# Two graph attention blocks on one core: the elu of the first block's heads gets its sum by an adding DMA and one more ScalarE pass, and the second block's row sums are made in column tiles

### What does this kernel compute?

```python
def gat_layer(x, src, dst, W, a_src, a_dst, b, heads, d_out):
    h = (x @ W).reshape(N, heads, d_out)
    e = leaky_relu((h * a_src).sum(-1)[src] + (h * a_dst).sum(-1)[dst], 0.2)
    ex = exp(e - segment_max(e, dst)[dst])
    z = segment_sum(ex, dst)
    return segment_sum(h[src] * (ex / z[dst])[:, :, None], dst) + b
def block(x):
    h = elu(gat_layer(x, ..., W1, heads, d_out))   # concatenated heads
    return layernorm(x + gat_layer(h, ..., W2, 1, 768))
x = block_0(x)    # 8 heads of 96
x = block_1(x)    # 4 heads of 512
```

### What was edited?

- The elu of heads 0 to 5 of block one: before, exp(v + b) and relu(v + b) on ScalarE, then min(exp, 1) + relu on VectorE. Now e = relu(-(v + b)), e = exp(-e), v = relu(v + b) on ScalarE, and v + e by an adding DMA on GpSimd's queue. VectorE has a `nop` that waits for the DMA in the place of the sum.
- In these heads ScalarE puts the pieces of 1/z out between the first three exponentials instead of ahead of them.
- The load of `p_b` waits for all adding DMAs of the head before, and not only for those of the first head.
- z of block two: four products of 32 output columns (widths 375, 375, 250, 250) that write partitions 0, 32, 64 and 96 of PSUM, in place of three products of 128 output columns (500, 375, 375). Out of PSUM in two passes instead of three, and turned by three matmuls instead of ten transposes.
- Pieces of the last weight matrix are split and stored one step sooner (the third pair beside the first head's features).

```diff
@@ constants @@
+    Z_PARTS = [(0, 375), (375, 375), (750, 250), (1000, 250)]
+    Z_COL = {c // P + i: 4 * i + j for j, (c, w) in enumerate(Z_PARTS) for i in range(w // P)}
...
-        LATE_AT = [LATE[i + 2] if i + 2 < KB else range(0) for i in range(KB)]
+        LATE_AT = [LATE[i + 3] if i + 3 < KB else range(0) for i in range(KB)]
...
+        def z_rows_in(n):
+            return 3 * min(n, HA) + 2 * max(n - HA, 0)
@@ gpsimd, per head g @@
+                if 1 <= g < HA - 1:
+                    v, e = elu_in(g - 1, 2)
+                    pool.wait_ge(e_done, g)
+                    pool.dma_start(v[0:CA], e[0:CA], accum_op=ALU.add).then_inc(elu_added, 16)
@@ sync, row_of_m @@
-                    added(sp, 1)
+                    added(sp, min(g, HA))
...
+            late_io(LATE[2])
@@ tensor @@
-            def turn_z(n, row):
-
-                pe.wait_ge(zi_done, 3 * (n + 1))
+            def turn_z(n):
+
+                pe.wait_ge(zi_done, z_rows_in(n + 1))
...
+                if n < HA:
+                    for t in range(T):
+                        last = nc.tensor.transpose(PS[0:P, 7, 2 * P + t:2 * P + t + 1], zb[CA:CA + 1, t * P:(t + 1) * P],
+                                                   ident[CA:CA + 1, CA:CA + 1])
+                else:
+                    for i in range(3):
+                        parts = len([w for _, w in Z_PARTS if w > i * P])
+                        last = nc.tensor.matmul(PS[0:P, 7, 2 * P + 4 * i:2 * P + 4 * i + parts],
+                                                zb[0:32 * parts, i * P:(i + 1) * P],
+                                                ident[0:32 * parts, 0:32 * parts:32], start=True, stop=True)
...
                 if c1 < 0:
                     pe.wait_ge(lo_done, HL[G1 + k] * T + t + 1)
-                    terms = [(ones[0:P, :], 0), (ones[0:P, :], 1)]
-                else:
-                    hs = [hh[0:P, k % 2, l, t, c1 * 128:(c1 + 1) * 128] for l in range(2)]
-                    terms = [(hs[0], 0), (hs[0], 1), (hs[1], 0)]
+                    for l in range(2):
+                        for j, (c, w) in enumerate(Z_PARTS):
+                            last = nc.tensor.matmul(PS[32 * j:32 * j + 32, bank, 0:w], ones[0:P, 0:32],
+                                                    ahl[0:P, l, t, c:c + w], start=t == 0 and l == 0,
+                                                    stop=t == T - 1 and l == 1)
+                    if t == T - 1:
+                        last.then_inc(z_done, 1)
+                    return
+                hs = [hh[0:P, k % 2, l, t, c1 * 128:(c1 + 1) * 128] for l in range(2)]
+                terms = [(hs[0], 0), (hs[0], 1), (hs[1], 0)]
@@ scalar @@
+            def elu_parts(n):
+
+                v, e = elu_in(n, 2)
+                act.wait_ge(v_done, n + 1)
+                if n == 0:
+                    act.wait_ge(nb1_done, 1)
+                nc.scalar.activation(e[0:CA], v[0:CA], ACT.Relu, bias=nb1[0:CA, n:n + 1], scale=-1.0).then_inc(neg_done, 1)
+                act.wait_ge(neg_done, n + 1)
+                nc.scalar.activation(e[0:CA], e[0:CA], ACT.Exp, scale=-1.0).then_inc(exp_v_done, 1)
+                elu_relu(n, CA, n, 2)
+
             def elu_high(n, width, at):
-                act.wait_ge(u_done, n + 1)
+                if n < HA - 2:
+                    act.wait_ge(elu_added, 16 * (n + 1))
+                else:
+                    act.wait_ge(u_done, n + 1)
...
                 if g >= 1:
                     act.wait_ge(a_used, T * g)
                     sums_out(slice(CA, CA + 1), 3 * ((g - 1) % 2))
-                    z_out(g - 1, CA, range(3))
                 for t in range(3):
                     exp(t)
+                    if g >= 1:
+                        z_out(g - 1, CA, [t])
...
                 if g >= 1:
-                    elu_exp(g - 1, CA, g - 1, 2)
-                    elu_relu(g - 1, CA, g - 1, 2)
+                    elu_parts(g - 1)
...
-                if i in (3, 7):
+                if i in (3, 7, 11):
                     split_jobs(LATE[i // 4])
...
                 act.wait_ge(z_done, k + 1)
-                sums_out(slice(0, 1), 3 * (5 * k % 2))
+                for parts, c, w in ((128, 0, 250), (64, 250, 125)):
+                    nc.scalar.activation(zb[0:parts, c:c + w], PS[0:parts, 3 * (5 * k % 2), c:c + w], ACT.Identity,
+                                         bias=eps_c[0:parts, 1:2]).then_inc(zi_done, 1)
@@ vector @@
+            dve.wait_ge(b_in, 32)
+            nc.vector.tensor_scalar(nb1[0:CA], b1[0:CA, 0:HA], -1.0, None, ALU.mult).then_inc(nb1_done, 1)
...
-                    if t == 5:
-                        elu_sum(g - 1, CA, 2)
                     if t == 7:
+                        dve.wait_ge(elu_added, 16 * g)
+                        nc.vector.nop().then_inc(u_done, 1)
                         low_of_head(g - 1)
...
-                if t == 4:
-                    split_jobs(LATE[1])
+                if t in (4, 6):
+                    split_jobs(LATE[t // 2 - 1])
```

More of the change, by code:

```diff
@@ L97, in gnn_kernel @@
         ones = sb("ones", [128, 128], F16)
+        nb1 = sb("nb1", [128, HA], F32)
         bigc = sb("bigc", [128, 1], F32)
@@ L243, in gnn_kernel @@
         relu_done = sem("relu_done")
+        neg_done = sem("neg_done")
+        nb1_done = sem("nb1_done")
+        elu_added = sem("elu_added")
         add_done = [sem(f"add_done{i}") for i in range(3)]
@@ L406, in stored_y, with elu_in @@
             return [16 * len(range(i, n % T, 4)) + 16 * (n // T) * len(range(i, T, 4)) for i in range(4)]
+        def z_rows_in(n):
+            return 3 * min(n, HA) + 2 * max(n - HA, 0)
+        def elu_in(n, at):
+            return (wf[:, 0:N], wf[:, N:2 * N]) if n == ELU_W else (ring[:, at, :], ring[:, at + 1, :])
         def pieces():
@@ L861, in z_step @@
                 if t == 1:
-                    turn_z(n, CA)
+                    turn_z(n)
                 if 4 <= t < 7:
@@ L886, in turn_z @@
                     pe.wait_ge(mt_used, rows(n + 1))
-                for t in range(T):
-                    last = nc.tensor.transpose(PS[0:P, 7, 2 * P + t:2 * P + t + 1], zb[row:row + 1, t * P:(t + 1) * P],
-                                               ident[row:row + 1, row:row + 1])
+                if n < HA:
[8 more added lines that the diff above has]
+                                                ident[0:32 * parts, 0:32 * parts:32], start=True, stop=True)
                 last.then_inc(zt_done, 1)
@@ L899, in spread_z @@
                 for t in range(c // P, (c + w) // P):
-                    last = nc.tensor.matmul(PS[:, 6, t * P - c:(t + 1) * P - c], rz[0:P, t:t + 1].to_broadcast([P, 128]),
+                    u = t if n < HA else Z_COL[t]
+                    last = nc.tensor.matmul(PS[:, 6, t * P - c:(t + 1) * P - c], rz[0:P, u:u + 1].to_broadcast([P, 128]),
                                             ident[0:P, 0:P], start=True, stop=True)
@@ L913, in _ @@
                 if 1 <= g < HA - 1:
-                    turn_z(g - 1, CA)
+                    turn_z(g - 1)
                     for q in range(3):
@@ L1037, in chunk @@
                     if (p - 2) % 5 == 0:
-                        pe.wait_ge(zi_done, 3 * (HA + (p - 2) // 5 + 1))
+                        pe.wait_ge(zi_done, z_rows_in(HA + (p - 2) // 5 + 1))
                     else:
@@ L1053, in chunk @@
                 if t == T - 1:
-                    last.then_inc(z_done if c1 < 0 else chunk_done, 1)
+                    last.then_inc(chunk_done, 1)
             turn_y(T - 2)
@@ L1094, in _ @@
                         if (c1 == 1 and t == 2) if joint else (c1 == 0 and t == 7):
-                            turn_z(HA + k, 0)
+                            turn_z(HA + k)
                         if c1 == 1 and (5 <= t < 8 if joint else 1 <= t < 4):
@@ L1131, in a_free @@
                     eng.wait_ge(chunk_done, CC * (g - G1))
-        def elu_in(n, at):
-            return (wf[:, 0:N], wf[:, N:2 * N]) if n == ELU_W else (ring[:, at, :], ring[:, at + 1, :])
         def out_free(eng, n):
```

### Where does the old version spend its time?

How to read it: one execution, slowest core, us unless ns; L and a number is a source line. 1 busy time by engine, 2 the same in 40 slices (tenths; PEclk the granted TensorE clock), 3 DMA queues, 4 the chain that set the end, 5 groups by cost and what they waited for, 6 DMA issues and landing times.

```text
span 1715.2 us, 21115 instructions
## 1 busy us (share of the span) xinstructions
PE 1454.4 (85%) x7670; PEld 1003.1 (58%) x7670; DVE 1166.6 (68%) x1764; ACT 623.2 (36%) x776; POOL 123.5 (7%) x199
## 2 busy tenths in 40 slices
PE   6889864777766889789899989999997899998897
PEld 3567653444433458668767545555553457886686
DVE  7788968889888847897447465865867531115884
ACT  3245334566656631151114224534534430000510
POOL 6000001111101100000001000000000010000010
PEclk9999986878778889899999999999998999999899
DMA  3145305677767835204333219268245374110032
GB/s 99 48 117 196 113 32 84 150 158 156 154 144 142 184 104 158 80 17 128 94 108 95 76 70 129 81 109 118 88 68 79 71 116 173 45 61 22 1 118 72
DMA packets 104222, 174.06 MB, mean 101 GB/s; under 512 B 55057, under 2 KB 72265, under 8 KB 101640
## 3 DMA queue, kind: packets, MB, share of 16 engines
q1 hardware_dynamic: 86952, 86.33, 22.5%
q0 software_dynamic: 17184, 86.55, 20.6%
HBM read 130.60 MB, written 38.50 MB: 99 GB/s over the span
## 4 chain that ended last, share of the span: by engine, by line
PE 53%; DVE 19%; DMA 12%; ACT 9%; issue 6%; DVEq 1%; POOL 0%; ACTq 0%; POOLq 0%; SPq 0%
PE PS L768 15%; PE PS L970 9%; PE PS L771 8%; PE PS L1049 7%; DMA pool_buf<-p_rows 5%; DVE ring L1601 5%; DMA h1s<-hl_out 4%; PE PS L809 4%; PE PS L900 3%; DVE ring L1661 2%; PE PS L847 2%; DVE ring L1651 2%; ACT pool_buf L1324 2%; ACT pool_buf L1312 2%; PE PS L876 1%
## 5 line engine op out<-in xcount | busy, mean ns | idle before, releaser
L1049 PE MATMUL PS<-areg,hreg 125*128 125x375 f16 (+1 forms) x1440 | 266.9, 343 | 10.2 <-DVE pool_buf L1688 8.5
L876 PE MATMUL PS<-areg,hreg 125*128 125x375 f32 (+1 forms) x480 | 199.6, 573 | 51.2 <-DVE areg L1736 51.2
L970 PE MATMUL PS<-hreg,areg 125*125 125x385 f16 (+1 forms) x1200 | 209.0, 335 | 14.2 <-ACT areg L1223 13.0
L1049 PEld LDWEIGHTS PS<-areg,hreg 125*128 125x128 f16 x1440 | 141.3, 99 | 127.7 <-DVE pool_buf L1688 8.9
L970 PEld LDWEIGHTS PS<-hreg,areg 125*125 125x125 f16 x1200 | 166.2, 140 | 55.6 <-issue 13.3
L876 PEld LDWEIGHTS PS<-areg,hreg 125*128 125x128 f32 x480 | 97.8, 211 | 146.7 <-issue 72.5
L1789 DVE CUSTOM_DVE_ANT_0 pool_buf<-PS,pool_buf 125x768 bf16<-125x768 f32 x40 | 36.7, 956 | 135.6 <-ACT hreg L1376 115.1
L809 PE MATMUL PS<-areg 128*125 x528 | 109.9, 352 | 17.3 <-issue 9.8
L768 PE MATMUL PS<-pool_buf 128*125 128x512 f16 x360 | 116.7, 394 | 9.1 <-DVE hreg L1864 7.7
L1216 ACT ACTIVATE ring<-ring,al_low 125x1250 f32<-125x1250 f32 x60 | 80.2, 1337 | 105.1 <-DVE ring L1651 104.8
L1525 DVE TENSOR_SCALAR areg<-areg,p_b 128x1250 f16 x176 | 96.0, 589 | 25.9 <-PE PS L809 16.7
(11 more groups left out here) (201 smaller groups left out, 2313.8 us busy)
## 6 DMA issues: line engine op xcount, KB each, us to landing
pool_buf<-p_rows POOLq DMA_DIRECT2D x39, 610.4 KB, 9.4
pool_buf<-x1t POOLq DMA_DIRECT2D x38, 375.0 KB, 3.3
p_b<-p_rows SPq DMA_DIRECT2D x10, 1250.0 KB, 10.7
hreg<-in_L_gnn_W SPq DMA_DIRECT2D x48, 256.0 KB, 4.9
h1s<-hl_out SPq DMA_DIRECT2D x28, 312.5 KB, 7.9
ring<-h1s POOLq DMA_DIRECT2D x10, 875.0 KB, 4.7
pool_buf<-in_L_gnn_W SPq DMA_DIRECT2D x32, 192.0 KB, 7.0
w2b_s<-pool_buf SPq DMA_DIRECT2D x32, 192.0 KB, 7.5
```

Source lines behind the costliest of these rows:

```text
L876: last = nc.tensor.matmul(PS[:, bank + q, 0:w], h0[0:P, t, g, :], a32[0:P, t, c:c + w], start=t == 0, stop=t == T - 1)
L970: last = nc.tensor.matmul(PS[0:P, b + i, 0:w], ahl[0:P, la, t, d * P:(d + 1) * P], hl2[0:P, lh, t, c:c + w], start=begin and la + lh == 0, ...
L1049: last = nc.tensor.matmul(PS[:, bank + q, 0:w], lhs, ahl[0:P, l, t, c:c + w], start=t == 0 and i == 0, stop=t == T - 1 and i == len(terms) ...
```

### What were the times without the change?

| what | value |
|---|---|
| time, median of 3 (range) | 1711.6 us (1710.37 to 1712.03) |
| the profiled execution's own time | 1717.04 us |
| its span in the profile | 1715.2 us |
| PE busy | 1454.4 us (85%) |
| DVE busy | 1166.6 us (68%) |
| ACT busy | 623.2 us (36%) |
| POOL busy | 123.5 us (7%) |
| chain that ended last, by engine | PE 53%, DVE 19%, DMA 12%, ACT 9%, issue 6% |
| DMA pool_buf<-p_rows (the adding DMAs) | 5% of the chain |
| DMA h1s<-hl_out | 4% of the chain |

### What was predicted before the run?

Block one's heads were taken as bound by the late adding DMA, then the elu chain; block two by TensorE, later VectorE. 11 + 17 + 4 = 32 us, cut to 28, gave 1684 us, range 1664 to 1705.

### Faster or slower?

The kernel now needs 0.74% less time.

The kernel after takes 1697.45 us (median; 1696.92 to 1701.4) beside 1710.98 us for the kernel before on the same chip: a ratio of 0.9926, 95% interval 0.9908 to 0.9943. That is 13.5 us less, where 27.6 us less were forecast. The kernel before took 1704.89 and 1705.51 us on the two chips where the experiments ran, so experiments are compared by their ratios to before.

What follows compares the result with a forecast made beforehand.

Steps and rivals of the forecast that it cites:

- 11 us for block one: Block one, six heads: each head ends some 2 us sooner, near 441, together about 11 us.
- 17 for z: Block two: z in side-by-side column tiles saves TensorE time over the heads, and its copies shrink; together 17 us.
- 4 for the last pieces: End of block two: about 4 of TensorE's 7.33 us wait go, as the last store of h1 comes next.
- cut from 32 to 28 in all: Whole kernel: 11 + 17 + 4 = 32 us, cut to 28 for overlap and mode changes on TensorE.
- this very chain: Block one's head end: three ScalarE passes (about 1.3 us each), adding DMA, high half, low half, two products (about 1.4 each).
- the bound on the gain: Block one: up to about 5.5 us a head could go, but the new elu chain leaves some 2 us.
- the strongest way to lose: Elu's DMA lands at 440 us, costing 3 us in six heads; column tiles gain nothing: about 1722 us; slower: chance 0.11.
- What I had put on both sides of it: Block one's head: ScalarE passes done near 427.5 us before the DMA; after it, near 435, the head ends near 441.
- 0.75 us a tile: Block two's z: 1.07 us a tile falls to 0.32, set by the longest column tile, 375 of 1250 columns.
- 6 + 4 + 4 + 1 us for the four heads: Block two's z: 6 us in the first head, about 4 in each of the next two (VectorE-limited), 1 in the last.
- 2 for the copies: Block two: the three copies of z, 1.59 us on the chain, fall by about 1 us each, say 2 in all.

### Why the kernel got faster by half of what was forecast

**The main cause.** The 13.5 us come from block two, and block one's part of the change gave nothing that the times show. With z in column tiles alone the kernel took 0.53% less (about 9 us), with the last pieces of the weight matrix split and stored sooner alone 0.15% less (about 2.5 us), and with block one's part alone 0.1% more, with an interval of -0.07% to +0.27%. The product of the three ratios, 0.9947 x 0.9985 x 1.001 = 0.994, agrees with the measured 0.9926 within the intervals. The forecast had 11 us for block one, 17 for z and 4 for the last pieces, cut from 32 to 28 in all. By the three runs these were about 0, 9 and 2.5.

**Where block one's gain went.** The forecast said that sooner adds and 1.45 us less work of VectorE would take 2 us from each head, 11 us in all. This step failed. VectorE had 1.37 us less to do in a head, and the last add of the weights was issued 2.2 us sooner in it (23.9 us behind the head's first maximum on VectorE, before 26.1). But a new wait took both back: the elu's sum by DMA took 10.42 us from issue to use where VectorE's instruction takes 1.45, and the high half, the low half and two products stood behind it in the engines' order. VectorE idled 6.04 us there, where it had idled 3.95 us for the weights' last add. The head that I had looked at went from 43.71 to 44.05 us, and five heads together from 220.7 to 217.6 us, 0.6 us a head. That is no more than the traces differ without the edit: in two more kernels with block one as before the five heads took 218.0 and 219.4 us.

Two runs show this wait to be the cause. With the sum back on VectorE, and all else of the change kept, a head took 39.17 us with VectorE busy for 38.90 of them, and the kernel was 1.2% faster than the change (0.9811 of before, where the change had 0.9926). With the DMA kept and its wait moved behind the head's last product, the idle time fell to 1.48 and 0.83 us, and the kernel was 0.85% faster than the change (0.9842 of before). I had named this very chain, as the bound on the gain and as the strongest way to lose; the mis-sized term was the DMA, about 7.5 us in the forecast (from 427.5 to 435) and 10.42 measured (from 426.1 to 436.6; 9.2 to 10.4 in the six heads). What I had put on both sides of it held: the DMA was issued 28.0 us behind the head's first maximum (28.3 forecast), and the head ended 5.6 us behind the DMA (6 forecast). My price for the strongest way to lose, 1722 us, doesn't come out of its own terms: 3 us in six heads on top of 1711.6 us are 1729.6, and 1725.6 if the last pieces still give 4.

**What made the weights' adds early.** I had put it down to two things: ScalarE's order, and the load of the rows moved out of their way. The load is not it. With the sum on VectorE and the load beside the adds again, the heads took 39.2 to 39.9 us (ratio to before 0.9778). Block one of that kernel is the one before with a single edit, ScalarE's new order, so the order is the cause. It takes the exponentials ahead of and between the pieces of 1/z. In the head that I compare, ScalarE had begun its first exponential 15.7 us behind the head's first maximum, having idled 6.53, 1.73 and 1.74 us for the three pieces; with the new order the second one begins at 11.2 us, and the last ReLU's add is issued at 23.9 us and not at 26.1. Block two of that kernel is the one of the change, and its two parts alone make 0.9947 x 0.9985 = 0.993; so the order by itself is worth about 1.5%, some 26 us (an estimate from the three ratios). It is the largest gain in the change, and the elu's DMA hid it.

**z in column tiles.** The forecast had the time of z fall by 0.75 us a tile, and 6 + 4 + 4 + 1 us for the four heads with 2 for the copies, 17 in all. The tiles do run side by side: eight products stood between starts 0.43 us apart, where six took 1.08. (By the Trainium skill, TensorEngine Tiling (Array Packing), Theoretical Speedup, 32 columns give up to four times; the trace has 2.5 here.) But a tile's period fell by 0.54 us and not by 0.75: the group itself saved 0.65, and about 0.1 us went ahead of z, where 0.31 us lay between starts and 0.22 before. (By the Trainium skill, TensorEngine Tiling (Array Packing), Key Properties, a change of the tiling mode drains TensorE; the longer gap agrees, though no run here separates it.)

The first head came out as forecast: the scaling by 1/z came 7.06 us sooner (1024.43 to 1017.37) where the first z group had been 1.17 us ahead, so 5.9 us went. In part that is luck. Eight tiles at 0.54 us give only 4.3, and the rest fits the copies of z (0.72 us in place of 1.59) and the turning products (0.64 us in place of 1.18 in the second head), which the forecast had counted apart or left out. From the row maxima ahead of it to this scaling, the three kernels with z as before took 136.0 to 136.3 us and the five with column tiles 130.0 to 130.7.

The second and third head are where the forecast of z failed: between the heads' first sums and the scaling behind them (1060.83 to 1117.98 before, 1053.74 to 1110.39 after) only 0.5 us went, where I had 4. TensorE was the limit there by next to nothing. VectorE needed 5.29 us for a tile in the kernel before already (1086.29 to 1091.58), where TensorE needed 4.96 (1086.79 to 1091.75), and VectorE's part of the second head ended 51.8 us behind its first sum in both kernels (1060.83 to 1112.67, 1053.74 to 1105.59). So a faster TensorE only waited more: its waits for the copied features rose from 7.7 to 14.0 us. So the 17 us were about 9 (5.6 to 12.4 by the interval), of which the first three heads place 5.9, 0.5 and 0.5; the rest isn't placed. The trace of the kernel before can't place it: from the first head's scaling to the last head's it took 350.7 us, with longer stores of h1, where two other kernels with z as before took 343.6 and 343.9, the one with z in column tiles alone 343.3, and the change 343.7.

**The last pieces.** Forecast 4 us, measured 2.5 alone (0.3 to 4.6 by the interval). TensorE's wait ahead of the last layer fell from 7.33 to 3.53 us, and to 3.24 with these pieces moved alone. That overstates the edit: the wait was 4.33 and 4.40 us in two kernels with these pieces split as before, so about 1 us of it is seen to go. The direction of the forecast held; its size rested on a long wait of one trace.

**Between the blocks.** The end of block one's last elu sum came 4.8 us sooner (630.91 to 626.13), the next stage's first sums only 2.5 us sooner (732.32 to 729.87). The windows of this stretch, before and after (stretch, length, busy time of PE, PEld, DVE, ACT and POOL, clock, DMA share, GB/s):

```profile
635.00:735.00 100.00, 81.57 (x499) 69.21 (x498) 78.14 (x207) 12.33 (x17) 5.17 (x10) 0.93 0.38 109
```

```profile
635.00:735.00 100.00, 81.60 (x487) 69.14 (x484) 77.80 (x202) 13.79 (x18) 4.14 (x8) 0.88 0.35 103
```

The mean granted clock was 0.88 of the full 2.4 GHz, that is more of the time at the lower level of 1.2 GHz, where it had been 0.93. It was 0.89 also in the two kernels with one part of block two's change each and block one as before, so these 2.3 us aren't put down to the change.

### What carries over to other kernels?

Work taken off the busiest engine is a gain only if other work of that engine fills the time until the answer comes. Here 1.45 us of VectorE's work went to a DMA of 10 us. With two products behind the wait the whole block-one part gave nothing; with the wait behind those products the kernel was 0.85% faster than that; and with the sum left on VectorE it was 1.2% faster. The intervals of these last two overlap, so the DMA shows no gain in either place. So price a moved operation by its latency against the work that stands between issue and wait, in program order (the Trainium skill, DMA: Bandwidth & Descriptors, Rules for kernel authors, says to issue a DMA early and wait on its semaphore late; the two runs with the wait early and late agree). And where two engines are close to even, as TensorE at 4.96 us and VectorE at 5.29 us a tile in block two's second head, a faster TensorE only waits longer. Last, test the parts of a change apart: the order of ScalarE's instructions, one line of this change, was worth about 1.5% and stayed unseen behind the DMA's wait.

### What did the hardware show?

- Four products with 32 output columns each and the same 125 input rows run side by side: 2 x 1250 columns in 0.43 us, where full-width products took 1.08 us.
- An adding DMA of 468.8 KB from SBUF to SBUF took 9.2 to 10.4 us in the heads' chain, nearly as long as one of 610.4 KB from DRAM (10.0 us in the median) as it ran beside it; VectorE's sum of the same tile took 1.45 us.
- The plain load of 1250 KB landed in 5.8 us (median) when it was issued behind the adds and in 11.0 us when issued beside them. With the sum on VectorE and the load beside the adds it landed in 8.5 us, and the adds still came in time: the head's period was 39.2 to 39.9 us.
